# Cross-attention and a gated expert layer: another order of work for the softmax in attention, and for the first two projection groups

## What was changed

Each engine's order in the attention loop is set anew, so that the scores, exponential and scaling of head h+2 are all done in iteration h (before, the scaling of head h+1 was). The scores and softmax of head 2 and its loads move into the second half of the last group; `load_bias`, `load_kq` and `load_v` for heads 2 and 3 move with them. `scale_probs` and `prob_scales` take one half at a time. The second half's `attn_rounded` and `attn_rest` of a head move to the start of the next iteration. In the first two groups ScalarE issues the two first token loads, the first products run with the contraction half outermost (`first_products`), and the splits for P6, P4 and P3 of group 1 move behind `keep_p1` and `make_c11`. In groups 1 to 10 the split of P6 moves behind the block after it.

```diff
@@ SyncE
-                sp.dma_start(t_raw[B11][:, c, :], ctx[B11, :, c, :]).then_inc(first_t_loaded[c], 16)
...
+                    if g == GROUPS - 1 and places[0] == 2:
+                        load_bias(2)
+                        load_kq(2)
                     for t in places:
                         store_c22(g, t)
+                    if g == GROUPS - 1 and places[0] == 2:
+                        load_bias(3)
+                        load_kq(3)
+                        load_v(2)
...
-            load_kq(2)
-            load_bias(2)
-            load_kq(3)
             sp.dma_start(acc[:, :, :], x.rearrange("b p d -> p b d")).then_inc(acc_loaded, 16)
...
             for h in range(H):
-                if h + 2 < H:
+                if 0 < h and h + 2 < H:
                     load_v(h + 2)
...
-                if h + 3 < H:
-                    load_bias(h + 3)
+                if h + 4 < H:
+                    load_bias(h + 4)
@@ GpSimd
             add_bias(1)
-            scale_probs(0)
+            scale_probs(0, 0)
+            scale_probs(0, 1)
+            add_bias(2)
+            scale_probs(1, 0)
+            scale_probs(1, 1)
+            add_bias(3)
+            scale_probs(2, 0)
+            scale_probs(2, 1)
             for h in range(H):
-                if h + 2 < H:
-                    add_bias(h + 2)
-                if h + 1 < H:
-                    scale_probs(h + 1)
                 for n in pieces_at(h):
                     piece_lo(n)
+                if h + 2 < H and h > 0:
+                    scale_probs(h + 2, 0)
+                    if h + 3 < H:
+                        add_bias(h + 3)
+                    scale_probs(h + 2, 1)
@@ ScalarE
+            for c in range(2):
+                act.dma_start(t_raw[B11][:, c, :], ctx[B11, :, c, :]).then_inc(first_t_loaded[c], 16)
...
-            for i in (S_P2, S_P5, S_P7):
+            for i in (S_P5, S_P7, S_P2):
                 next_hi(0, i)
             for g in range(1, GROUPS - 1):
-                if g == 1:
-                    next_hi(0, S_P6)
-                    next_hi(0, S_P4)
-                next_hi(g - 1, S_P3)
+                if g > 1:
+                    next_hi(g - 1, S_P3)
                 for t in range(PLACES):
                     keep_p1(g, t)
...
+                if g == 1:
+                    for i in (S_P6, S_P4, S_P3):
+                        next_hi(0, i)
...
             exp_scores(1, 0)
+            exp_scores(1, 1)
             for t in (2, 3):
                 make_c21(g, t)
-            exp_scores(1, 1)
+            exp_scores(2, 0)
+            exp_scores(2, 1)
             for h in range(H):
-                if h + 2 < H:
-                    exp_scores(h + 2, 0)
-                attn_rounded(h, 0)
+                if h > 0:
+                    attn_rounded(h - 1, 1)
...
                 for n in pieces_at(h):
                     piece_hi(n)
+                if 0 < h and h + 2 < H:
+                    exp_scores(h + 2, 0)
+                attn_rounded(h, 0)
+                if h + 1 < H:
+                    copy_probsT(h + 1, 0)
+                if 0 < h and h + 2 < H:
                     exp_scores(h + 2, 1)
                 if h + 1 < H:
-                    copy_probsT(h + 1, 0)
                     copy_probsT(h + 1, 1)
-                attn_rounded(h, 1)
+            attn_rounded(LAST, 1)
@@ VectorE
                 if g == 1:
                     next_lo(0, S_P7)
-                    next_lo(0, S_P6)
-                next_lo(g - 1, S_P4)
-                next_lo(g - 1, S_P3)
+                else:
+                    next_lo(g - 1, S_P4)
+                    next_lo(g - 1, S_P3)
...
                 for t in range(PLACES):
                     make_c11(g, t)
+                if g == 1:
+                    for i in (S_P6, S_P4, S_P3):
+                        next_lo(0, i)
...
-            prob_scales(0)
+            prob_scales(0, 0)
+            prob_scales(0, 1)
             bias_and_max(1)
             for t in (2, 3):
                 make_c22(g, t)
+            prob_scales(1, 0)
+            prob_scales(1, 1)
+            bias_and_max(2)
             for t in (2, 3):
                 make_c12(g, t)
+            prob_scales(2, 0)
+            prob_scales(2, 1)
             for h in range(H):
                 before, after = tiles_at(h)
-                if h + 1 < H:
-                    prob_scales(h + 1)
-                if h + 2 < H:
+                ahead = 0 < h and h + 2 < H
+                if ahead:
                     add_scores_bias(h + 2, 0)
                     take_max(h + 2, 0)
+                if h > 0:
+                    attn_rest(h - 1, 1)
                 for n, t in before:
                     add_out(n, t)
+                if ahead:
+                    prob_scales(h + 2, 0)
                 attn_rest(h, 0)
-                if h + 2 < H:
+                if ahead:
                     add_scores_bias(h + 2, 1)
                     take_max(h + 2, 1)
+                    prob_scales(h + 2, 1)
                 for n, t in after:
                     add_out(n, t)
-                attn_rest(h, 1)
                 if h < TURNS[0]:
                     for t in range(HALF * h, HALF * (h + 1)):
                         begin_sum(t)
+            attn_rest(LAST, 1)
@@ TensorE
                     do_p4(g, places)
+                    if beside:
+                        make_scores(2, 0)
+                        make_scores(2, 1)
                     do_p3(g, places)
             for h in range(H):
                 before, after = tiles_at(h)
-                if h + 2 < H:
+                if 0 < h and h + 2 < H:
                     make_scores(h + 2, 0)
                 for n, t in before:
                     put_out_next(n, t)
                 attend(h, 0)
-                if h + 2 < H:
+                if 0 < h and h + 2 < H:
                     make_scores(h + 2, 1)
```

More of the change, by code:

```diff
@@ L540, in add_bias, with scale_probs @@
                                    ALU.add).then_inc(bias_made, 1)
-            def scale_probs(h):
+            def scale_probs(h, half):
                 p = h % 2
[L544 to L549, removed]
+                a, b = HALF * half, HALF * (half + 1)
+                pool.wait_ge(scale_made, 2 * h + half + 1)
+                pool.tensor_tensor(probs[p][:, a:b, :], probs[p][:, a:b, :],
+                                   prob_scale[:, p, a:b].unsqueeze(2).broadcast_to([P, HALF, P]),
+                                   ALU.mult).then_inc(probs_scaled, 1)
             def piece_lo(n):
@@ L723, in _ @@
                     keep_u2(g, t)
-                next_hi(g, S_P6)
                 for t in range(PLACES):
                     keep_u3(g, t)
+                next_hi(g, S_P6)
                 next_hi(g, S_P7)
@@ L1036, in _ @@
                 next_lo(g, S_P5)
-                next_lo(g, S_P6)
                 for t in range(PLACES):
                     make_c22(g, t)
+                next_lo(g, S_P6)
                 next_lo(g, S_P7)
@@ L1066, in take_max, with prob_scales @@
                                   negate=True).then_inc(max_made, 1)
-            def prob_scales(h):
+            def prob_scales(h, half):
                 p = h % 2
[L1070 to L1076, removed]
+                a, b = HALF * half, HALF * (half + 1)
+                dve.wait_ge(exp_made, 2 * h + half + 1)
+                dve.reciprocal(sums_inv[:, p, a:b], sums[:, p, a:b]).then_inc(sums_inverted, 1)
+                dve.wait_ge(sums_inverted, 2 * h + half + 1)
+                dve.tensor_tensor(prob_scale[:, p, a:b], sums_inv[:, p, a:b], row_scale[:, a:b],
+                                  ALU.mult).then_inc(scale_made, 1)
             def attn_rest(h, half):
@@ L1246, in operands, with first_products @@
                 return ((w_hi[i][:, own], w_lo[i][:, own]), (t_hi[i][:, c, :], t_lo[i][:, c, :]))
+            def first_products():
+                for c in range(2):
+                    pe.wait_ge(first_w_lo, c + 1)
+                    pe.wait_ge(first_t_lo, c + 1)
+                    for t in range(PLACES):
+                        ins = three(chain[t][:, :], *operands(0, S_P1, t, c), start=c == 0, stop=c == 1)
+                        if c == 1:
+                            ins.then_inc(products, 1)
             def product(g, i, t, to, start):
                 for c in range(2):
-                    if g == 0 and i == S_P1 and t == 0:
-                        pe.wait_ge(first_w_lo, c + 1)
-                        pe.wait_ge(first_t_lo, c + 1)
                     ins = three(to, *operands(g, i, t, c), start=start and c == 0, stop=c == 1)
@@ L1265, in forms_made @@
             def forms_made(g, i):
-                if not (g == 0 and i == S_P1):
-                    pe.wait_ge(w_lo_made[i], g + 1)
+                pe.wait_ge(w_lo_made[i], g + 1)
                 if (g == 0 and i != S_P1) or g == X_FIRST:
@@ L1272, in do_p1 @@
```

(6 more changed lines are left out.)

## The program it belongs to

```python
h = rmsnorm(layernorm(x)) * ln_weight                 # (8, 128, 512)
q = (h   @ w_q.T).reshape(8, 128, 32, 128)
k = (ctx @ w_k.T).reshape(8, 128, 32, 128)
v = (ctx @ w_v.T).reshape(8, 128, 32, 128)
s = einsum('bqhd,bkhd->bhqk', q, k) + position_bias    # per head, 8 x (128 x 128)
p = where(mask, softmax(where(mask, s, -inf)), 0)
attn = einsum('bhqk,bkhd->bqhd', p, v).reshape(8, 128, 4096)
x1 = x + tanh(g_xattn) * (layernorm(x) + attn @ w_out.T)
y  = layernorm(x1)
out = x1 + tanh(g_ffn) * (y @ W_base.T + b_base + top-2-of-8 rank-16 experts(y))
```

## The kernel as it stood

| | before |
|---|---|
| median of 3 runs | 909.78 us (909.44 to 911.39) |
| the profiled execution's own time | 909.38 us |
| its span | 907.6 us |
| PE (TensorE matmul) busy | 851.3 us, 94% of the span |
| DVE (VectorE) busy | 481.0 us, 53% |
| ACT (ScalarE) busy | 422.5 us, 47% |
| POOL (GpSimd) busy | 417.6 us, 46% |
| chain of waits that ended last | PE 56%, DVE 16%, ACT 15%, issue 8% |
| PE transposes (L1342) idle before, on POOL probs (L547) | 15.7 us |

### One profiled run, no edit

How to read it: one execution, slowest core, us unless ns; L and a number is a source line. 1 busy time by engine, 2 the same in 40 slices (tenths; PEclk the granted TensorE clock), 3 DMA queues, 4 the chain that set the end, 5 groups by cost and what they waited for, 6 DMA issues and landing times.

```text
span 907.6 us, 12552 instructions
## 1 busy us (share of the span) xinstructions
PE 851.3 (94%) x4338; PEld 711.2 (78%) x4338; DVE 481.0 (53%) x794; ACT 422.5 (47%) x1043; POOL 417.6 (46%) x301
## 2 busy tenths in 40 slices
PE   8979999999999899999996788799999999989997
PEld 6768888888888778888885767678888888878886
DVE  6864444434424763432432575666556655565664
ACT  5534444444545354344433545555555555554332
POOL 0274537245361715435131455555555555454365
PEclk9999999999999989999998789999999999999999
DMA  5455663646446163534485737555555555351001
GB/s 208 163 177 193 232 206 131 221 140 209 175 139 219 56 222 135 197 132 147 157 266 186 265 132 229 169 170 177 192 181 171 168 176 185 127 175 59 12 36 59
DMA packets 93135, 149.62 MB, mean 165 GB/s; under 512 B 7312, under 2 KB 44304, under 8 KB 93072
## 3 DMA queue, kind: packets, MB, share of 16 engines
q1 hardware_dynamic: 93072, 148.81, 48.6%
HBM read 96.36 MB, written 52.43 MB: 164 GB/s over the span
## 4 chain that ended last, share of the span: by engine, by line
PE 56%; DVE 16%; ACT 15%; issue 8%; DMA 2%; POOL 2%; SPq 0%; ACTq 0%; DVEq 0%; POOLq 0%
PE chain L1231 9%; PE chain L1232 9%; PE chain L1233 9%; ACT probs L736 8%; PE extra L1231 8%; PE extra L1233 7%; PE extra L1232 7%; DVE probs L1058 4%; DVE neg_max L1065 4%; ACT attn_hi L761 3%; ACT probsT L754 3%; DVE attn_lo L1082 2%; PE extra L1369 1%; PE extra L1372 1%; PE extra L1375 1%
## 5 line engine op out<-in xcount | busy, mean ns | idle before, releaser
L510 POOL TENSOR_TENSOR w_lo<-w_raw,w_hi 128x1024 fp32r<-128x1024 f32 x33 | 81.9, 2483 | 211.7 <-ACT w_hi L629 211.7
L736 ACT ACTIVATE probs<-probs,neg_max 128x128 f32<-128x128 f32 x256 | 99.7, 391 | 165.9 <-DVE neg_max L1065 165.9
L1369 PE MATMUL extra<-wo_hi,attn_hi 128*128 128x512 f32 x240 | 105.6, 440 | 6.2 <-DVE acc L1091 4.8
L1082 DVE TENSOR_TENSOR attn_lo<-chain,attn_hi 128x512 fp32r<-128x512 f32 x64 | 44.3, 692 | 121.4 <-ACT attn_hi L761 121.4
L1231 PE MATMUL chain<-t_hi,w_hi 128*128 128x512 f32 x256 | 101.2, 395 | 3.4 <-ACT kept_p L667 3.4
L1372 PE MATMUL extra<-wo_lo,attn_hi 128*128 128x512 f32 x240 | 102.4, 427 | 0.0
L1375 PE MATMUL extra<-wo_hi,attn_lo 128*128 128x512 f32 x240 | 101.8, 424 | 0.0
L1233 PE MATMUL chain<-t_hi,w_lo 128*128 128x512 f32 x256 | 100.6, 393 | 0.0
L1232 PE MATMUL chain<-t_lo,w_hi 128*128 128x512 f32 x256 | 100.6, 393 | 0.0
L538 POOL TENSOR_TENSOR full_bias<-mask_bias,pos_bias 128x1024 f32<-128x1024 f32 x32 | 76.5, 2392 | 51.9 <-DMA pos_bias<-in_bias 42.0
L629 ACT ACTIVATE w_hi<-w_raw 128x1024 fp32r<-128x1024 f32 x59 | 62.3, 1057 | 81.5 <-PE extra L1233 66.1
(11 more groups left out here) (154 smaller groups left out, 1866.4 us busy)
## 6 DMA issues: line engine op xcount, KB each, us to landing
kT<-k_scr SPq DMA_DIRECT2D x32, 512.0 KB, 3.7
qT<-q_scr SPq DMA_DIRECT2D x32, 512.0 KB, 4.7
v<-v_scr SPq DMA_DIRECT2D x32, 512.0 KB, 4.3
v_scr<-dve_out SPq DMA_DIRECT2D x48, 256.0 KB, 2.8
k_scr<-dve_out SPq DMA_DIRECT2D x48, 256.0 KB, 2.2
q_scr<-dve_out SPq DMA_DIRECT2D x48, 256.0 KB, 2.0
w_raw<-in_w_k SPq DMA_DIRECT2D x16, 512.0 KB, 4.7
w_raw<-in_w_q SPq DMA_DIRECT2D x16, 512.0 KB, 4.5
```

The lines of the kernel that those rows point to most:

```text
L510: pool.tensor_tensor(w_lo[i][:, :], w_from[i][:, :], w_hi[i][:, :].bitcast(F32), ALU.subtract).then_inc(w_lo_made[i], 1)
L736: ins = act.activation(probs[p][:, b, :], probs[p][:, b, :], ACT.Exp, bias=neg_max[:, p, b:b + 1], scale=1.0, accum_out=sums[:, p, b:b + 1])
L1369: pe.matmul(bank, ah[:, at], wh, start=first, stop=False, skip_group_check=True)
```

## A guess before measuring

The prediction took TensorE as busiest but not quite the bound in the attention loop, losing time to GpSimd's scaling, with a larger hole at the handover; 10 + 10 + 2 = 22 us less gave 888 us, between 878 and 901.

## On the chip

Faster: a run takes 5.4% less time than it did.

The kernel after takes 860.51 us (median of 4 runs, 860.09 to 861.36), the kernel before beside it 909.61 us: a ratio of 0.9457, 95% interval 0.9441 to 0.9474, or 49 us less. That is 17.5 us under the lower end of the forecast's range.

The account below looks back on a forecast made before the run.

Parts of the forecast that it names:

- nearly the bound: Attention loop, 700 to 840 us: TensorE busy 133.23 of 140 us, the missing 6.8 us mostly transposes waiting for GpSimd's scaling.
- 0.4 us a head: Attention loop: the gain expected per head from scaling the probabilities an iteration earlier, out of 0.52 us missing per head.
- loop term: Attention loop after 580 us: scaling an iteration earlier gives 10 us over roughly 25 heads.
- handover: 470 to 640 us: TensorE waits 25.9 us; starting head 2 in the last projection group is credited with 10 us.
- the sum: Whole kernel: 10 us loop, 10 us handover and 2 us first two groups, 22 us less, 888 us.
- The limit: Handover: acc still loads after the last stores, so DVE waits before head 3's bias add and maximum; only 10 us credited.
- the granted clock would rise: Handover, 500 to 520 us: fewer TensorE gaps should lift the granted clock from 0.71; no time given.
- 2 us were forecast for groups 0 and 1: First two projection groups: the one 4.5 us wait on dve_out should shrink, giving 2 us, little of it certain.
- The other side: Loop: second-half prob_scales delays add_out, holding an output bank 0.4 us longer per head; 13 us lost, 923 us; slower 0.10.

## Review

### Why the prediction was right in direction and wrong in size

The main cause of the measured gain, 49 us, is the attention loop: 31.6 us from head 2 on. Before, its period was set by a ring of ScalarE and VectorE work, 10.80 us long, in which TensorE has no part: round and rest the second half of a head, make the factors, add the bias, find the maximum, take the exponential, twice, and copy. The change takes two pieces out of that ring, the second half's rounding and rest and the making of the factors, and one of the two copies of the transposed probabilities, and the loop falls to what TensorE needs: 10.01 us a head where the projection has its full share, 7.2 to 7.3 us in heads 4 to 6, where it has half. With both pieces put back the kernel took 877.64 us and the ring was there again at 10.32 us; with either alone put back it took 861 to 862 us, as after. By the trace with both put back, the two pieces make about 18 of the 31.6 us. The other 14 fit for the most part the one copy that was still out of the ring (0.48 us a head over some 24 heads, an estimate of 11.5 us from the two chains of waits); no run puts that copy back alone.

**What bounds the loop.** The forecast took TensorE to be nearly the bound, with its waits on GpSimd's scaling as the loss. This step failed. Those waits were where the ring showed itself, not what made it. In the kernel before with one wait changed, so that GpSimd starts only when both halves' factors are made, about 0.3 us later, the time fell by 23 us to 888.52 us: the 128x4 operation that makes the second half's factors no longer ran beside GpSimd and took 0.16 us in the median, not 0.93. And in the kernel after with the scaling put back to just before its use nothing was lost. That moving the scaling forward can help all the same is in part luck: it takes the making of the factors out of the ring, which the forecast did not have in view.

**The price per head.** The forecast priced the loop by TensorE's idle time, 6.8 us in 13 heads, credited 0.4 us a head, and got 10 us for the heads after 580 us. It was 0.79 us a head (172.8 to 160.2 us over the 16 heads 8 to 23), and 18.1 us from head 8, at 588 us, on. Idle time was too low a price here: the same matmuls were "busy" 164.47 us in before and 160.20 us in after. The period less the time that TensorE needs for a head, 10.80 less 10.01 us, gives it.

**The light heads.** The forecast's loop term began at 580 us; heads 4 to 7 (546 to 588 us) lay in its handover, 470 to 640 us, with no term of their own. There the ring ran at about its 10.8 us while TensorE had 7.2 us of work; that is 11.5 us which the sum did not hold.

**The handover.** 10 us were credited for starting head 2 in the last projection group. From the start of that group to head 2 the change gave 5.3 us (1.8 lost to the added scores, 7.1 won); with head 2 put back into the loop the kernel lost 5.6 us. The limit was named rightly: TensorE stands 11.2 us on VectorE, which stands 10.4 us in front of the bias and maximum for the load of `acc` (the running sum of the output), issued behind the last stores and 12.04 us long (read from the waits; no run takes that load away). That the granted clock would rise was right too: from 500 to 520 us it is 0.88, against 0.71 before.

**The projection groups.** 2 us were forecast for groups 0 and 1, from a wait of 4.5 us for VectorE's output; that wait is gone, and the two groups gave 5.6 us. Group 7 was not looked at: 6.3 us, of which 3.45 were TensorE's wait for copies that stood behind a split on ScalarE, and about 2.6 the matmuls after it at a granted clock of 0.50. With the orders of all projection groups put back the kernel lost 11 us.

**The other side.** The feared wait of `add_out` behind the second half's factors did not come: TensorE waits for an accumulator tile once, 2.8 us, in the handover.

### What to carry to other kernels

Where the turns of a loop take nearly the same time and the busiest engine still has gaps, follow the chain of waits for one whole turn: if it closes without that engine, the ring sets the period, and the gain from cutting it is the period less that engine's own spacing, more in the turns where the engine has less to do. Look inside the ring for an operation that takes longer than its size: here a 128x4 operation was worth 23 us and one changed wait removed it. And where an engine works in order, place a step that waits for a slow producer behind the short copies that the matmuls wait for.

### What the runs showed of the hardware

A VectorE operation with both inputs in SBUF, of 4 elements a partition, took 1.01 us in place of 0.16 to 0.17 when it started 0.05 us into a GpSimd operation of about 1.05 us, and ended 0.02 us behind it. A reduction (one input) and an addition that reads PSUM ran at 0.68 to 0.69 us beside GpSimd, as without it. The Trainium skill, in "SBUF — State Buffer", section "SBUF: two separate sides", says that a VectorE operation with two SBUF inputs and a GpSimd operation that reads SBUF take turns on a shared pair of ports, held by the one that started first for its whole instruction; this trace agrees, with 1.01 us in place of 0.16. What the tables of busy time do not show is the effect: the blocked operation counts as busy, and it stood in the ring that set the period of over 20 heads.
